# Another order of fills, Gram units and layer 1, unread matmuls in the last round, and placements on VectorE

### What does this kernel compute?

```python
e = jnp.stack([tbl_0[ids[:, 0]], ..., tbl_25[ids[:, 25]]], axis=1)      # 2048 x 26 x 128
sd = jnp.einsum('bfd,bd->bf', e, dense)
ss = jnp.einsum('bfd,bgd->bfg', e, e)
z = jnp.concatenate([dense, sd, ss[:, iu, ju]], axis=1)                 # iu, ju: upper triangle
h = jnp.concatenate([z, dense], axis=1)                                 # 607 columns
h = jnp.maximum(h @ W_top1 + b_top1, 0.0)                               # 512
h = jnp.maximum(h @ W_top2 + b_top2, 0.0)                               # 256
y = h @ W_top3
```

### What was edited?

In rounds 1 to 6 fill 0 goes ahead of the first lookup, fill 3 ahead of the last lookup half, and fills 4 to 7, the Gram halves and the quarters of layer 1 alternate in another way. ScalarE's list follows, with the split of the dots behind fill 3. Round 6 takes over layer 2 of round 5. In round 7, groups of 10 matmuls that nothing reads stand between the fills, the Gram units are interleaved with layer 1, VectorE places five of the waiting vectors, and it makes the lower part of layer 1's result after all moves of Gram products.

```diff
@@ -15,6 +15,7 @@
 ONEHOTS = 2
 ROW_BUFFERS = 9
 IDLE_MATMULS = 12
+WARM_MATMULS = 10
 IDS_BUFFERS = 2
 DMA = 16
 
@@ -153,6 +154,7 @@
         looked_up = sem("looked_up")
         looked_moved = sem("looked_moved")
         chip_placed = sem("chip_placed")
+        chip_placed_by_dve = sem("chip_placed_by_dve")
         turned = sem("turned")
         turned_moved = sem("turned_moved")
         gram_ready = sem("gram_ready")
@@ -447,10 +449,10 @@
                 if to_come < DOUBLES:
                     take(to_come, 0)
                     take(to_come, 1)
+                turn(i, 0)
                 if i >= 2:
                     relu2(i - 2, 0)
                 place_second(d, (2, 3, 4))
-                turn(i, 0)
                 for x in tables[0:1]:
                     take(to_come, x)
                 if i >= 2:
@@ -461,47 +463,57 @@
                     take(to_come, x)
                 place_dense(i)
                 turn(i, 2)
-                if i < LAST:
-                    split(i - 1)
                 turn(i, 3)
+                split(i - 1)
                 for x in tables[2:3]:
                     take(to_come, x)
-                turn(i, 4)
+
+            def last_round():
+                act.wait_ge(gram_ready, LAST * UNITS)
+                turn(LAST, 0)
+                for m in range(C2):
+                    relu2(LAST - 2, m)
+                turn(LAST, 1)
+                place_second(LAST // 2, (5, 6, 7, 8, 9))
+                turn(LAST, 2)
+                place_dense(LAST)
+                turn(LAST, 3)
+                turn(LAST, 4)
+                split(LAST - 1)
+                turn(LAST, 5)
+                turn(LAST, 6)
+                turn(LAST, 7)
+                relu1(LAST - 1, 0)
+                relu1(LAST - 1, 1)
 
             def first_half_of_512(i):
                 d, tables = tables_ahead(i)
                 act.wait_ge(gram_ready, i * UNITS)
                 take(d, 5)
+                turn(i, 0)
                 relu2(i - 2, 0)
-                turn(i, 0)
                 take(d, 6)
-                relu2(i - 2, 1)
                 place_first(d)
                 take(d, tables[0])
+                relu2(i - 2, 1)
                 turn(i, 1)
                 place_dense(i)
                 take(d, tables[1])
                 turn(i, 2)
+                turn(i, 3)
                 split(i - 1)
-                turn(i, 3)
                 take(d, tables[2])
-                turn(i, 4)
-
-            for i in range(1, PAIRS):
+
+            for i in range(1, LAST):
                 if i % 2:
                     second_half_of_512(i)
                 else:
                     first_half_of_512(i)
-                turn(i, 5)
-                if i == LAST:
-                    split(i - 1)
-                turn(i, 6)
-                if i < LAST:
-                    turn(i, 7)
+                for t in range(4, FILLS):
+                    turn(i, t)
                 relu1(i - 1, 0)
                 relu1(i - 1, 1)
-                if i == LAST:
-                    turn(i, 7)
+            last_round()
             copy(dots_hi[:, KT - 1], dots[:, KT - LAST % 2]).then_inc(last_hi, 1)
             act.wait_ge(split_lo, LAST)
             act.wait_ge(last_written[1], DMA)
@@ -630,6 +642,10 @@
                     build_onehot(d, x, 1)
                     if i == 1:
                         split_w1(2, 1)
+                if i == LAST:
+                    dve.wait_ge(gram_ready, LAST * UNITS)
+                    nc.vector.tensor_copy(vecs[:, :, G + 1:G + 1 + EARLY].rearrange("d s x -> d x s"),
+                                          staged[:, 1:2 * EARLY:2]).then_inc(chip_placed_by_dve, 1)
                 if i >= 2:
                     mix(i - 2)
                 for x in tables[2:3]:
@@ -653,9 +669,9 @@
                 for x in tables[1:2]:
                     build_onehot(d, x, 0)
                     build_onehot(d, x, 1)
-                upper, lower = (h1_hi, h1_lo) if i < LAST else (late_hi[0], late_lo[0])
-                lower_h1(i - 1, 0, upper, lower)
-                lower_h1(i - 1, 1, upper, lower)
+                if i < LAST:
+                    lower_h1(i - 1, 0, h1_hi, h1_lo)
+                    lower_h1(i - 1, 1, h1_hi, h1_lo)
                 move_gram(i, 2)
                 d, tables = tables_ahead(i + 1)
                 for x in tables[0:1]:
@@ -676,6 +692,8 @@
                 dve.wait_ge(out_written[i % 2], i // 2 * DMA)
                 nc.vector.tensor_scalar(y[:, i % 2], sums, 1.0, None, ALU.mult).then_inc(y_moved, 1)
 
+            for b in range(2):
+                lower_h1(LAST - 1, b, late_hi[0], late_lo[0])
             last_split(0, KT - 1, dots[:, KT - LAST % 2])
             for m in range(C2):
                 dve.wait_ge(layer2_ready, (LAST - 1) * C2 + m + 1)
@@ -728,7 +746,9 @@
             def gram(i, u, half):
                 n = i * UNITS + u
                 if u == 0 and half == 0:
-                    pe.wait_ge(chip_placed, (i + 1) * X)
+                    pe.wait_ge(chip_placed, (i + 1) * X - (EARLY if i == LAST else 0))
+                    if i == LAST:
+                        pe.wait_ge(chip_placed_by_dve, 1)
                     pe.wait_ge(dense_placed, i + 1)
                 if u % (UNITS // TILES) == 0 and half == 0:
                     pe.wait_ge(turned_moved, i * FILLS + (u // (UNITS // TILES) + 1) * CHUNKS)
@@ -785,6 +805,12 @@
             pe.wait_ge(ident_ready, 1)
             pe.wait_ge(gram_cleared, 2)
             pe.wait_ge(ones_ready, 1)
+            def keep_warm():
+
+                for n in range(WARM_MATMULS):
+                    nc.tensor.matmul(look_ps[0][:, 0:NS], table_hi[:, 0, n % M, :], table_hi[:, 1, 0:2].rearrange("p m d -> p (m d)"),
+                                     start=True, stop=True)
+
             pe.wait_ge(ids_first_ready, 1)
             spread_ids(0)
             spread_ids(1)
@@ -812,29 +838,29 @@
                 d, (a, b, c) = tables_ahead(i)
                 if i >= 2:
                     layer2(i - 2, 0)
+                turn(i, 0)
                 look_up(d, a, 0)
-                turn(i, 0)
                 look_up(d, a, 1)
                 if i >= 2:
                     layer2(i - 2, 1)
+                turn(i, 1)
                 look_up(d, b, 0)
-                turn(i, 1)
                 look_up(d, b, 1)
                 if i >= 2:
                     layer3(i - 2)
+                turn(i, 2)
                 look_up(d, c, 0)
-                turn(i, 2)
+                turn(i, 3)
                 look_up(d, c, 1)
-                turn(i, 3)
-                turn(i, 4)
                 layer1(i - 1, 0)
                 gram(i, 0, 0)
-                turn(i, 5)
+                turn(i, 4)
                 layer1(i - 1, 1)
                 gram(i, 0, 1)
+                turn(i, 5)
                 layer1(i - 1, 2)
+                gram(i, 1, 0)
                 turn(i, 6)
-                gram(i, 1, 0)
                 layer1(i - 1, 3)
                 turn(i, 7)
                 gram(i, 1, 1)
@@ -843,30 +869,37 @@
                     for half in (0, 1):
                         for x in tables[u - 2:u - 1]:
                             look_up(d, x, half)
+                        if not tables and half:
+                            layer2(i - 1, u - 2)
                         gram(i, u, half)
 
 
-            layer2(LAST - 2, 0)
             turn(LAST, 0)
-            layer2(LAST - 2, 1)
+            keep_warm()
             turn(LAST, 1)
+            keep_warm()
+            layer3(LAST - 2)
             turn(LAST, 2)
+            keep_warm()
             turn(LAST, 3)
-            layer3(LAST - 2)
-            for u in (0, 1):
-                gram(LAST, u, 0)
-                gram(LAST, u, 1)
+            keep_warm()
+            gram(LAST, 0, 0)
             turn(LAST, 4)
+            gram(LAST, 0, 1)
+            layer1(LAST - 1, 0)
+            gram(LAST, 1, 0)
             turn(LAST, 5)
-            layer1(LAST - 1, 0)
             layer1(LAST - 1, 1)
+            gram(LAST, 1, 1)
             turn(LAST, 6)
             layer1(LAST - 1, 2)
+            turn(LAST, 7)
+            keep_warm()
+            gram(LAST, 2, 0)
+            gram(LAST, 2, 1)
             layer1(LAST - 1, 3)
-            turn(LAST, 7)
-            for u in (2, 3):
-                gram(LAST, u, 0)
-                gram(LAST, u, 1)
+            gram(LAST, 3, 0)
+            gram(LAST, 3, 1)
 
             def last_layer2(i, upper, lower, ready):
 
```

### What did one profiled run look like?

How to read it: one execution, slowest core, us unless ns; L and a number is a source line. 1 busy time by engine, 2 the same in 40 slices (tenths; PEclk the granted TensorE clock), 3 DMA queues, 4 the chain that set the end, 5 groups by cost and what they waited for, 6 DMA issues and landing times.

```text
span 390.8 us, 12538 instructions
## 1 busy us (share of the span) xinstructions
PE 342.6 (88%) x5636; PEld 277.2 (71%) x5636; DVE 243.3 (62%) x196; ACT 174.6 (45%) x217; POOL 254.4 (65%) x270
## 2 busy tenths in 40 slices
PE   3999998959899989998999989898999887458695
PEld 1666666746787878777978878787878777348595
DVE  4999999668918972887559764796389321102222
ACT  3445545045640684068423853466317743713211
POOL 6777777777777777777777777777777776002100
PEclk9999999978999999999999999999999996655789
DMA  7998112355323664365426752565336424101020
GB/s 200 255 242 288 47 50 53 83 169 144 90 84 84 192 99 118 83 192 88 129 57 191 123 123 57 170 144 99 81 111 173 71 57 140 38 3 54 13 66 0
DMA packets 33252, 43.58 MB, mean 112 GB/s; under 512 B 20457, under 2 KB 22212, under 8 KB 33200
## 3 DMA queue, kind: packets, MB, share of 16 engines
q1 hardware_dynamic: 24017, 25.82, 24.1%
q0 software_dynamic: 8416, 16.88, 19.3%
q10 hardware_dynamic: 767, 0.09, 0.2%
HBM read 35.67 MB, written 7.09 MB: 109 GB/s over the span
## 4 chain that ended last, share of the span: by engine, by line
PE 68%; issue 13%; ACT 8%; DVE 7%; DMA 2%; ACTq 1%; SPq 0%; DVEq 0%
PE look_ps L715 31%; PE mlp_ps L760 11%; PE gram_ps L741 10%; PE turn_ps L725 8%; DVE onehot L542 6%; ACT vecs L366 5%; PE mlp_ps L774 4%; PE mlp_ps L702 2%; ACTq L510 1%; DMA table_raw<-in_tbl 1%; DMA bounce<-products 1%; ACT w_hi L366 1%; PE look_ps L880 0%; ACT staged L366 0%; DVE w_lo L603 0%
## 5 line engine op out<-in xcount | busy, mean ns | idle before, releaser
L341 POOL DMA_INDIRECT rows<-in_tbl,ids_sb x256 | 249.6, 975 | 79.1 <-issue 77.1
L542 DVE TENSOR_TENSOR onehot<-ids_wide,row_ps 125x2048 fp32r<-125x2048 int32 x60 | 136.5, 2284 | 17.5 <-PE look_ps L715 17.5
L715 PE MATMUL look_ps<-onehot,table_hi 125*128 125x512 f32 x320 | 134.8, 421 | 9.9 <-DVE onehot L542 5.6
L715 PE MATMUL look_ps<-onehot,table_lo 125*128 125x512 f32 x320 | 127.8, 399 | 0.0
L366 ACT ACTIVATE vecs<-turn_ps 128x512 f32<-128x512 f32 x64 | 78.0, 1218 | 78.5 <-PE turn_ps L725 78.2
L715 PEld LDWEIGHTS look_ps<-onehot,table_hi 125*128 125x128 f32 x320 | 61.5, 192 | 29.6 <-issue 8.4
L715 PEld LDWEIGHTS look_ps<-onehot,table_lo 125*128 125x128 f32 x320 | 61.6, 192 | 11.1
L741 PEld LDWEIGHTS gram_ps<-vecs 128*27 128x27 f32 x4096 | 44.9, 108 | 30.5 <-issue 22.4
L741 PE MATMUL gram_ps<-vecs 128*27 128x27 f32 x4096 | 54.2, 196 | 13.9 <-issue 9.5
L553 DVE COPY products<-gram_ps 128x432 f32<-128x432 f32 x32 | 19.3, 606 | 61.8 <-PE gram_ps L741 61.7
L725 PE MATMUL turn_ps<-ident,rows 128*128 128x128 f32 x256 | 42.4, 291 | 13.5 <-ACT vecs L366 13.5
(11 more groups left out here) (75 smaller groups left out, 246.5 us busy)
## 6 DMA issues: line engine op xcount, KB each, us to landing
ids_wide<-in_ids_t SPq DMA_DIRECT2D x30, 256.0 KB
bounce<-products SPq DMA_DIRECT2D x7, 864.0 KB, 3.8
table_raw<-in_tbl SPq DMA_DIRECT2D x10, 448.0 KB
rows<-in_tbl,ids_sb POOLq DMA_INDIRECT x256
dots<-bounce SPq DMA_DIRECT2D x84, 26.0 KB
dots<-in_dense_t SPq DMA_DIRECT2D x8, 128.0 KB
w_raw<-in_w_rows SPq DMA_DIRECT2D x4, 256.0 KB, 17.8
bounce<-products SPq DMA_DIRECT2D x2, 432.0 KB, 2.4
```

Of the source, the lines that this page charges most:

```text
L341: nc.gpsimd.indirect_dma_start(out=rows[:, buffer, at, :], out_offset=None, in_=table[gathered[g]], in_offset=bass.IndirectOffsetOnAxis(ap ...
L542: nc.vector.tensor_tensor(onehot[:, n % ONEHOTS], ids.unsqueeze(1).to_broadcast([TP, MH, WIDE]), rows_at.unsqueeze(2).to_broadcast([TP, MH ...
L715: last = nc.tensor.matmul(look_ps[x % 2][:], part[:, x, m, :], onehot[:, n % ONEHOTS, m % MH, :], start=(m == 0 and part is table_hi), sto ...
```

### How long did it take before?

| what | value |
|---|---|
| median of 3 runs | 391.06 us (390.47 to 394.71) |
| profiled execution, its own time | 392.72 us |
| its span | 390.8 us |
| mean granted TensorE clock | 0.943 of full |
| TensorE matmul busy | 342.6 us (88%) |
| VectorE, ScalarE, GpSimd busy | 243.3, 174.6, 254.4 us |

### What did the forecast say?

TensorE was taken to bound rounds 1 to 6, ScalarE's work and then the dots' trip to gate the last round. 326.6 - 4 + 3 + 15.5 + 17 = 358, plus a 21 us tail, 379; predicted 380 us, 373 to 387.

### What happened to the run time?

Run time went down by 3.5%.

The changed kernel took 378.41 us (median of 4 executions, 375.37 to 380.83) against 391.69 us (390.47 to 394.71) of the kernel before on the same chip: ratio 0.9646, 95% interval 0.954 to 0.9752. The four executions fall into two pairs, 375.4 and 376.3 us at a mean granted clock of 0.995, and 380.6 and 380.8 us at 0.982 and 0.977. The profiled one (376.25 us, span 374.4 us) is of the short pair, so the two traces differ by 16.4 us where the medians differ by 13.3 us.

A forecast was written before the change was run, and what follows sets the result against it.

The forecast's parts named there:

- The sum: Whole kernel: 326.6 - 4 + 3 + 15.5 + 17 puts the end of the Gram units near 358 us, against 369.8.
- The next gate: Last round: layer 1 waits for the dots' write, read back, landing and split, about 15.5 us after the start; before, 27.
- 9.5 us before the first Gram unit: Last round, ScalarE: 4 fills, two relus, one 2.8 us placement and the dense copy take 9.5 us; before, 14.6 us.
- 17 us: Last round, from layer 1 to the Gram units' end: 12.7 us at full clock, about 17 with cold start and ScalarE waits.
- The tail of 21 us: Kernel end, after the last Gram units: stays 21 us, taking 358 to 379 us.
- Rounds 1 to 6 were to end 1 us earlier in all: Rounds 1 to 6: 4 us saved on fill waits, round 6 some 3 us later through layer 2 of round 5.
- about 43 of every 45 us: Rounds 1 to 6: TensorE bounds them, busy for about 43 of every 45 us.
- Layer 2 of round 5 was to lengthen round 6 by 3 us: Round 6 takes over layer 2 of round 5 and ends some 3 us later; the last round starts without it.
- one copy group of about 3 us: Last round: VectorE takes one ScalarE copy group of about 3 us.
- 0.7 us: Rounds 1 to 6: each gains 0.7 us, not 1.3, from the vanished fill wait; 6 rounds give 4 us.
- The rival: Later ScalarE relu delays VectorE's mixing and a one-hot build, 2 us per middle round, last-round clock low: 396 us; slower 0.05.
- at half clock: Last round: runs at half clock from 335 us; one pair of layer 1 quarters took 5.46 us cold, 2.76 warm.

### Why was the prediction right?

380 us was forecast and 378.41 us measured. The mechanism held; the closeness is in part luck. The sum went by the trace and put the last Gram half at 358 us; in the profiled execution it ended at 353.4 us. Two of the four executions took 4 to 5 us more than that one, and so the median came near 380 us.

The main cause: in the last round, layer 1 of round 6 began 26.4 us after round 6's Gram products were stored. The dots that it needs had landed 13.0 us after that store and lay for 12.1 us, because ScalarE's and TensorE's lists had four Gram halves, six fills and layer 2 ahead of the split. In the changed kernel the dots landed 13.0 us after the store too, and layer 1 began 14.3 us after it, gated by nothing but this trip. That is 12.1 us of the 16.4 us between the two traces. With layer 1 alone put back in its old place (behind four Gram halves and two fills, the split behind the second of them), in the kernel without unread matmuls, it began 19.2 us after the store instead of 13.6 us, and the kernel took 380.76 us instead of 376.82 us; measured against the kernel before on its own chip, the loss is 2.8 us. The other 7.2 us came of what else left the front of the round or changed places there.

- The next gate was to be layer 1, about 15.5 us after the start of the round (the end of TensorE's work on round 6): it is, at 15.3 us by the same count. TensorE stood ready 3.5 us earlier and waited for the split of the dots. The estimate came from a store of 3.8 us and issues of 7.5 us plus landing; they measured 3.9 us, 7.75 us, and 3.15 us for the last landing, counted from the start of its issue.
- ScalarE was to need 9.5 us before the first Gram unit, instead of 14.6 us: it is 9.8 us by the same count.
- 17 us were forecast from layer 1 to the last Gram half: 15.1 us, against 16.2 us before. The cold start that was feared there was 3.4 us at half clock. The tail of 21 us measured 21.1 us.
- Rounds 1 to 6 were to end 1 us earlier in all (4 us less, 3 us more for layer 2 of round 5): TensorE's work on round 6 ended 3.7 us earlier, some 2 us of them because the profiled execution was spared a dip of the clock in round 1. Here and in the 17 us lies the difference between 358 and 353.4 us.
- TensorE was said to be busy for about 43 of every 45 us of rounds 1 to 6. In the kernel before it was busy for 227.4 of the 243.3 us from round 0's store to round 6's, 42 of every 45; nothing in the sum hangs on it.
- Layer 2 of round 5 was to lengthen round 6 by 3 us: it is 2.2 us by the run that moved it back. It was counted as work that the last round is rid of; but with it back in the last round the kernel took 378.03 us against 376.82 us, and 14.1 us less than the kernel before on its own chip against 14.2 us. No gain of the move is to be seen.
- VectorE was to take one copy group of about 3 us off ScalarE: true and worth nothing measurable. With ScalarE placing the five vectors again the kernel took 378.47 us; the wait for the dots covers it. Both moves undone at once was not run, and how the 4.9 us by which the first Gram half came earlier divide among them and the order of the copies stays open.
- 0.7 us were forecast for each of the middle rounds, 4 us in all: the wait of the fills, 6.3 us over five rounds, went as forecast, and layer 1's wait for the split took 2.5 us back, 0.5 us a round. With the old middle order put back the kernel took 381.72 us, 3.3 us more, with overlapping spreads. Not foreseen were 3.3 us of stalls on issue in the changed kernel's middle rounds.
- The rival, a relu that comes later on ScalarE and holds back each middle round by 2 us, did not show: from round 0's store to round 6's it took 240.2 us, and 243.3 us before.
- The prediction called the last round one "at half clock". It was, from 325.5 to 332.3 us, from 335.7 to 359.6 us and from 366.4 to 373.2 us, but this was no cause that can be measured. The kernel before with ten unread matmuls in five places ran with 18 us at the lower level instead of 33 us, in 391.64 us against 390.98 us; the changed kernel without them took 376.82 us against 378.41 us. The unread matmuls bought nothing.

The Trainium skill, in "TensorE: Matmul & The Clock Gate", section "HAM oscillation — how this bites in real kernels", prices time at 1.2 GHz at one half of its length. By that rule, and as an estimate, the 15 us less at the lower level in the kernel before would have brought 7.5 us; the measured ratio was 1.0012 (interval 0.9974 to 1.005). No run here shows the rule wrong for matmuls that nothing else holds back: TensorE was not what bounded this stretch.

### What carries over to other kernels?

When a stage is slow and its clock is low, ask first what the engine waits for: a low clock can be the sign of waiting and not its cause. In a stage without spare work, find the longest trip that no engine can shorten (here the store and the reading back: 11.3 to 14.1 us in eight traces) and let nothing in any engine's list stand between its end and its consumer; what is moved out of the stage beyond that only lengthens a wait. To see whether there is something to gain, read from the trace when the data landed and when its consumer began: 12.1 us lay between them here.

### What did the hardware show that was not expected?

Rows of Gram halves stall on issue. A half is 64 matmuls of 27 columns and 64 weight loads and took 0.74 us at full clock in most places. Two Gram units in a row, 256 matmuls, stalled once or twice for 0.7 to 2.9 us in every place of rounds 6 and 7 where they stood in a row, in the middle of a half where the program has no wait: 2.90 and 1.95 us in the last round before, 2.91 and 2.08 us with unread matmuls around them, 1.66 and 2.40 us with layer 1 in its old place. Layer 2 between the halves made the stalls smaller: in round 6, without unread matmuls, they were 2.3 us with the four halves in a row and 0.4 us with layer 2 between them. But larger matmuls in between are no cure. In the last round of the changed kernel 0.33 us was left, and 0.33 to 1.07 us in four kernels with the same order there; and in its middle rounds single halves between fills and quarters of layer 1 stalled for 1.62 and 1.36 us, which they did not in the kernel before.

The page points to the fetch of instructions; its DMA part for the changed kernel (queue, kind, packets, MB, share):

```profile
q8 instruction: 45, 0.74, 0.8%
```

These are packets of 16,384 bytes, 45 for the 11,372 matmuls and weight loads of the changed kernel and 44 for the 11,272 of the kernel before, so 253 and 256 for each. In none of the eight traces did two of them start within 3.3 us of one another. Two halves in a row, 256 instructions, took 1.3 to 1.8 us. In the kernel without unread matmuls and with layer 2 back in the last round, TensorE's row of Gram halves of round 6 went on at 316.98 us, ran 128 matmuls and went on again at 320.43 us: 3.45 us for 256 instructions. The kernel before has the same step in round 6, from 322.87 to 326.32 us.

The stalls and the packets go together. From round 0's Gram units on, the eight traces have 39 waits of TensorE on issue that are longer than 0.4 us, and each of them ended 1.2 to 1.6 us after the end of such a packet. The two longest, 2.90 and 2.91 us, ended behind the two packets that took longest, 2.95 and 2.50 us, where the packets at the others took 0.9 to 1.4 us.

The Trainium skill, in "Runtime: NRT & Kernel Launch", section "Instruction fetch mechanics", says that the instruction memory is refilled in 16 KiB blocks of 256 instructions and that the cost of crossing a block is mostly hidden. The block size agrees with the trace. If the stalls are this refill, it was not hidden here and cost up to 2.9 us at a place. That the fetch is the cause is argued from sizes, spacings and times, not shown by a run that changed the fetch alone.
